# A decoder block whose loops are written out and whose row maxima go straight into the query stack

## The chip, the cores and the metric

The kernel runs as one launch on one core of a Trainium2 chip. The metric is the device time of an execution in microseconds; the time of a kernel is the median of its runs. Beside the runs stands one execution taken by the hardware profiler, from which every row below comes. Five engines run their own instruction streams and meet at semaphores: TensorE (PE), VectorE (DVE), ScalarE (ACT), GpSimd (POOL) and SyncE (SP); DMA copies are issued here by SP and ACT.

## What is computed

A pre-norm decoder block on x of shape [8, 256, 512], in float32. Three residual steps, each on the layer norm of x; from the reference, cut:

```python
# 1. gated delta rule: 16 key heads, 2 value heads each, over two sequences of 512 in the tests' own shape
qkv = conv4(x @ W_qkv.T);  z = x @ W_z.T          # causal depthwise convolution, 4 taps
kk = kk / max(norm(kk), 1e-12)
Sk = k_t . state;  delta = (v_t - Sk) * beta_t     # per token, a scan over the sequence
state = state * decay_t + k_t x delta;  o = q_t . state
y = (rmsnorm(o) * silu(z)) @ W_out.T
# 2. cross-attention over the feature axis: 16 heads of 16 channels (the 256 tokens), 512 targets, 512 sources
dot = q k / sqrt(16);  dot = mask * dot - (1 - mask) * 1e6
out = (softmax(dot) * mask) v
# 3. feed-forward of width 2048
hidden = fwht(silu(x @ W1.T) * (x @ W3.T));  out = hidden @ W2.T     # fwht: Walsh-Hadamard transform
```

Here the batch is 8 and a sequence has 256 tokens, so there are 2048 tokens in all, and step 2 has 8 batches of 16 heads with a 512 by 512 score matrix each.

## The kernel before, in words

Everything runs in one launch, stage behind stage: layer norm and gates, `delta_net` (lines 278 to 1084), `cross_attention` (from 1126), a layer norm, `feed_forward` (from 1788), the store. Each stage is a block in which every engine has a stream written by hand; the order of the instructions on an engine is the order in which its Python code calls them. An `Event` is a semaphore with a count per round (a head's section, an attention unit): `wait(engine, round, i)` waits for the i-th increment of that round, `wait_before` for all of the round before.

In `delta_net` the work is cut into 16 heads (HK) times 4 sections of 512 tokens (NSEC). A section's code projects, convolves (`pj`, L439, the first matmuls of a section's own code; L447 follows), inverts the triangular systems of its chunks and updates the state. `run` (L1006) emits it for PE, ACT and DVE: `head(0)` and `head(15)` are written out, heads 1 to 14 are the body of a hardware loop, `Fori` at L1016. SP's and POOL's streams of this stage are already written out. At the end of a turn of the loop each engine takes a branch back to the loop's start; within it, a wait's value is computed with register instructions (L59).

In `cross_attention` a unit is half the heads (8) of a batch, 16 units in all, two buffers by the half f. The stacked operands `q_stack` and `k_stack` have 128 rows: 64 of data in four pieces, some of the masks, and rows 126 and 127 (R_MAX, R_MAX + 1) of the query stack hold the negated row maxima as a high and a low part, so that one matmul gives masked scores less their row's maximum. A unit has 32 steps (STEPS). At step n of unit u, PE runs pass 2 (`pe_scores`, L1384: keys on the partitions, with all 128 rows), and pass 1 of 30 steps ahead (`pe_pass1`, L1360: only 126 rows, targets on the partitions), from which DVE takes the row maximum (L1614). So almost all of unit u + 1's pass 1 lies inside unit u. ACT takes the exponential of pass 2's scores (L1546) into `probs`, and PE multiplies these with the values (`av`, L1396) one group of four steps later; at step 1 PE also computes the next unit's source values (`pe_source_values`, L1344). Scores have two buffers in each pass, so PE runs at most two steps ahead of DVE or ACT.

Eight steps of pass 1 are a group g of maxima, four groups a unit. When a group's eight columns are full, PE turns them (`pe_turn_max`) into an 8 by 128 tile `turn`, ACT writes the high part of the negated maxima (`act_max`, L1493), DVE the low part. Then ACT issues two DMAs of 8 rows of 512 bytes into a DRAM tensor `row_maxima` (`act_max_out`, L1504), and later one that brings them back into the two rows of the query stack (`act_max_in`, L1510). For unit u + 1, groups 0, 1 and 2 are negated at steps 11, 19 and 27 of unit u, sent out at 13, 21 and 29, and brought in at 20, 28 and (group 2) step 4 of unit u + 1; group 3 has steps 3, 5 and 12. `act_max` waits until the copies to DRAM of the group before have landed (event `mw`), since they read the tile that it writes. `pe_scores` waits at step 0 for the copies of groups 0 and 1 and at step 16 for 2 and 3 (events `mr0`, `mr1`, by the parity of the group). The code of a unit is emitted by `batches` (L1193): units 0, 1, 14 and 15 are written out, units 2 to 13 are a loop over six batches on PE, ACT and DVE.

SP feeds the attention's stacks by way of DRAM (`stack`) and copies mask rows into them (L1255). In `feed_forward` PE's and POOL's streams are written out, SP's loads, ACT's slices (L1896 and L1903) and DVE's groups (L1920 to L1927) are loops.

Of the kernel before, what the change touches and what calls it, by code (L numbers as in the profile page):

```python
# [277 lines left out]
def delta_net(nc, y_all, xh, xl, w_d, conv_w, cols, lmask, half_mask, beta, decay_rows):  # L278
# [10 lines left out]
    with ExitStack() as ctx:  # L289
# [716 lines left out]
        def run(eng, prologue, section, epilogue):  # L1006

            def head(hk, first, last):
                for bp in range(NSEC):
                    prev = (hk, bp - 1) if bp else None if first else (hk - 1, NSEC - 1)  # L1010
                    nxt = (hk, bp + 1) if bp < NSEC - 1 else None if last else (hk + 1, 0)
                    section(eng, Section(hk, bp), bp, hk, prev, nxt, first, not last)

            prologue(eng)
            head(0, True, False)
            with eng.Fori(1, HK - 1) as hk:  # L1016
                head(hk, False, False)
            head(HK - 1, False, True)
            epilogue(eng, Section(HK - 1, NSEC - 1), HK - 1)
# [106 lines left out]
def cross_attention(nc, x_all, cols, a, down_parts):  # L1126
# [6 lines left out]
    with ExitStack() as ctx:  # L1133
# [42 lines left out]
        max_d = nc.dram_tensor("row_maxima", [2, 2, 8, P], F32).ap()  # L1176
# [7 lines left out]
            s1=STEPS, rm=STEPS, mt=4, mxh=4, mxl=4, mr0=32, mr1=32, mw=128, sw=64, s2=STEPS, ex=STEPS,  # L1184
# [8 lines left out]
        def batches(eng, start, unit):  # L1193

            start(eng)
            for f in range(2):
                unit(eng, f, 0, f, True, True)
            with eng.Fori(1, BATCH - 1) as b:
                for f in range(2):
                    unit(eng, b * 2 + f, b, f, True, True)  # L1200
            for f in range(2):
                unit(eng, (BATCH - 1) * 2 + f, BATCH - 1, f, f == 0, False)
# [171 lines left out]
        def pe_scores(pe, u, f, n):  # L1374

            if n % 16 == 0:
                E["mr0"].wait(pe, u, n + 15)
                E["mr1"].wait(pe, u, n + 15)
# [108 lines left out]
        def act_max(act, u, g):  # L1487
            E["mt"].wait(act, u, g)
            if g == 0:
                E["mw"].wait_before(act, u)  # L1490
            else:
                E["mw"].wait(act, u, 32 * g - 1)
            act.activation(mxh[:, :], turn[0:8, 0:P], ACT.Copy, scale=-1.0).then_inc(E["mxh"].sem, 1)  # L1493

        def act_max_out(act, u, g):
# [3 lines left out]
            if g >= 2:  # L1499
                E[f"mr{g % 2}"].wait(act, u, 15)  # L1500
            else:
                E[f"mr{g % 2}"].wait_before(act, u)
            for i, part in enumerate((mxh, mxl)):
                act.dma_start(max_d[g % 2, i], part[:, :].bitcast(F32)).then_inc(E["mw"].sem, 16)  # L1504

        def act_max_in(act, u, f, g):

            E["mw"].wait(act, u, 32 * g + 31)
            h0 = 4 * (g % 2) + g // 2
            act.dma_start(qs[f][R_MAX:R_MAX + 2, h0:h0 + 3:2, :].bitcast(F32),  # L1510
                          max_d[g % 2].rearrange("o (h q) t -> o h (q t)", h=2)).then_inc(E[f"mr{g % 2}"].sem, 16)
# [13 lines left out]
        def act_start(act):  # L1525
# [3 lines left out]
            for g in range(3):  # L1529
                act_max(act, 0, g)  # L1530
                act_max_out(act, 0, g)
                if g < 2:
                    act_max_in(act, 0, 0, g)

        def act_unit(act, u, b, f, has1, has2):
            for n in range(STEPS):
# [14 lines left out]
                if n == 4:  # L1551
                    act_max_in(act, u, f, 2)
                elif n == 3:
                    act_max(act, u, 3)
                elif n == 5:
                    act_max_out(act, u, 3)
                elif n == 12:
                    act_max_in(act, u, f, 3)
                elif n in (11, 19, 27) and has1:
                    act_max(act, u + 1, n // 8 - 1)  # L1560
                elif n in (13, 21, 29) and has1:
                    act_max_out(act, u + 1, n // 8 - 1)
                elif n in (20, 28) and has1:
                    act_max_in(act, u + 1, 1 - f, n // 8 - 2)
# [223 lines left out]
def feed_forward(nc, x_all, xh, xl, wd_hi, wd_lo, wd_in, load_down, a):  # L1788

    with ExitStack() as ctx:  # L1790
# [19 lines left out]
        def _(sp):  # L1810
# [10 lines left out]
            with sp.Fori(1, GROUPS) as g:  # L1821
                load(g, False)
# [65 lines left out]
        def _(act):  # L1888
# [15 lines left out]
            slices(0)  # L1904
            with act.Fori(1, GROUPS * NW) as r:
# [3 lines left out]
        def _(dve):  # L1909
# [19 lines left out]
            group(0)  # L1929
            with dve.Fori(1, GROUPS) as g:  # L1930
# [163 lines left out]
```

## Time and profile before

| | |
|---|---|
| median of 3 runs | 4286.8 us (4286.59 to 4287.48) |
| profiled execution, its own time | 4285.89 us |
| its span | 4284.1 us |
| PE busy | 3929.7 us (92%) |
| DVE busy | 2938.0 us (69%) |
| ACT busy | 2431.1 us (57%) |
| POOL busy | 630.9 us (15%) |

Busy times leave out register, branch, semaphore and DMA-issuing instructions. The 1.8 us between the span and the execution's own time lie around the span. In the profile, the delta heads run to about 2880 us, the attention's units from about 3023 to 3681, the feed-forward from 3740 to 4273. The granted clock is TensorE's, as a share of its upper level.

### The profile page before, as it was taken

What the parts mean: (1) busy time and instruction counts of PE and PEld (TensorE: products, weight loads), DVE (VectorE), ACT (ScalarE), POOL (GpSimd) and SP (SyncE); (2) the same over time, 40 slices, a digit from 0 to 9 for tenths busy, and PEclk for the clock granted to TensorE, in tenths of its full rate; (3) what the DMA queues carried; (4) which work ended last, traced back from release to release, by engine and by line L of the source; (5) the groups of instructions that cost most, each with busy time, mean ns of one, the idle gap of its engine ahead of it and who ended that gap; (6) DMA issues with size and microseconds to landing.
All of it is one profiled execution on the core that took longest, in us unless ns stands there. A gap on an engine that the chain in (4) does not pass through costs nothing. (4 is left out here: it accounts for less than half of the span.)

```text
span 4284.1 us, 75444 instructions
## 1 busy us (share of the span) xinstructions
PE 3929.7 (92%) x26288; PEld 2918.3 (68%) x26288; DVE 2938.0 (69%) x5022; ACT 2431.1 (57%) x4813; POOL 630.9 (15%) x585
## 2 busy tenths in 40 slices
PE   3899999999999999999999999995798989699998
PEld 2677777777777777777777777773444444488886
DVE  3788888887887878888888888884555555422222
ACT  2677677776676767767677767762345454411111
POOL 0000000000000000000000000002346554400110
PEclk8999999999999999999999999997899999899999
DMA  2010111010100101011010110002656665210001
GB/s 77 16 43 26 34 36 34 26 39 20 38 31 26 43 17 44 26 34 36 16 44 26 34 36 33 27 16 58 106 99 108 105 113 90 81 43 10 20 15 40
DMA packets 156748, 188.82 MB, mean 44 GB/s; under 512 B 13340, under 2 KB 97052, under 8 KB 156348
## 3 DMA queue, kind: packets, MB, share of 16 engines
q1 hardware_dynamic: 153916, 182.62, 18.1%
q8 instruction: 229, 3.75, 0.4%
q10 hardware_dynamic: 2432, 1.05, 0.2%
q14 instruction: 171, 1.40, 0.1%
HBM read 151.31 MB, written 30.15 MB: 42 GB/s over the span
## 5 line engine op out<-in xcount | busy, mean ns | idle before, releaser
L406 PE MATMUL pj<-xh,w_hi 128*128 128x512 f32 x1536 | 684.1, 445 | 16.8 <-DVE w_lo L745 16.5
L406 PE MATMUL pj<-xh,w_lo 128*128 128x512 f32 x1536 | 607.4, 395 | 0.0
L406 PE MATMUL pj<-xl,w_hi 128*128 128x512 f32 x1536 | 601.0, 391 | 0.0
L1056 POOL TENSOR_TENSOR silu_z<-silu_z,exp_z 128x512 f32<-128x512 f32 x128 | 185.2, 1468 | 2643.6 <-ACT exp_z L632 2643.6
L1614 DVE TENSOR_REDUCE row_max<-s 128x1 f32<-128x512 f32 x512 | 340.8, 686 | 281.6 <-PE s L1360 278.4
L1546 ACT ACTIVATE probs<-s 128x512 f32<-128x512 f32 x512 | 293.1, 595 | 325.2 <-PE s L1384 321.1
L406 PEld LDWEIGHTS pj<-xh,w_hi 128*128 128x128 f32 x1536 | 291.0, 189 | 65.6 <-DVE w_lo L745 17.0
L406 PEld LDWEIGHTS pj<-xh,w_lo 128*128 128x128 f32 x1536 | 288.7, 188 | 66.0
L406 PEld LDWEIGHTS pj<-xl,w_hi 128*128 128x128 f32 x1536 | 292.2, 190 | 50.1 <-issue 14.8
L1384 PE MATMUL s<-q_stack,k_stack 128*128 128x512 f32 x512 | 251.9, 494 | 72.6 <-DMA q_stack<-row_maxima 68.3
L811 DVE SCALAR_TENSOR_TENSOR conv_v<-conv_in,conv_w_section,conv_v 128x512 f32<-128x512 f32 x384 | 287.8, 750 | 10.7 <-ACT conv_v L615 1.6
L612 ACT ACTIVATE conv_in<-pj 128x512 f32<-128x512 f32 x256 | 153.8, 601 | 209.6 <-PE pj L406 95.0
L686 ACT ACTIVATE t_and_u<-tp 128x512 f16<-128x512 f32 x320 | 190.9, 597 | 121.4 <-PE tp L499 120.5
L835 DVE TENSOR_TENSOR_SCAN decays<-decays,beta_diag 128x386 f32<-128x386 f32 x256 | 243.7, 953 | 0.0
L1360 PE MATMUL s<-k_stack,q_stack 126*128 126x512 f32 x512 | 228.6, 449 | 16.0 <-DMA k_stack<-mask_stack 9.2
L623 ACT ACTIVATE exp_z<-pj 128x512 f32<-128x512 f32 x128 | 76.4, 597 | 276.7 <-PE pj L406 276.7
L462 PE MATMUL pj<-wo_hi,u_final 128*128 128x512 f32 x512 | 224.1, 438 | 5.4 <-ACT u_final L661 5.2
L891 DVE TENSOR_TENSOR x_all<-x_all,pj 128x512 f32<-128x512 f32 x256 | 174.0, 684 | 79.2 <-PE pj L462 78.2
L1384 PEld LDWEIGHTS s<-q_stack,k_stack 128*128 128x128 f32 x512 | 98.4, 193 | 181.9 <-ACT probs L1546 90.6
L462 PE MATMUL pj<-wo_lo,u_final 128*128 128x512 f32 x512 | 202.3, 395 | 0.0
L899 DVE TENSOR_TENSOR v_tok<-v_tok,delta_first 128x512 f32<-128x512 f32 x128 | 88.6, 692 | 165.5 <-ACT delta_first L718 151.9
L1920 DVE TENSOR_TENSOR f_silu<-f_lin,f_silu 128x512 f32<-128x512 f32 x64 | 44.1, 689 | 230.2 <-PE f_lin L1851 230.2
(257 smaller groups left out, 9925.5 us busy)
## 6 DMA issues: line engine op xcount, KB each, us to landing
w_raw<-in_w_in SPq DMA_DIRECT2D x128, 256.0 KB, 6.2
decays<-decay_by_head SPq DMA_DIRECT2D x64, 512.0 KB, 3.8
decays<-decay_by_head SPq DMA_DIRECT2D x64, 256.0 KB, 5.1
q_stack<-qk_parts SPq DMA_DIRECT2D x128, 128.0 KB
k_stack<-qk_parts SPq DMA_DIRECT2D x128, 128.0 KB
f_raw<-in_f_w SPq DMA_DIRECT2D x32, 256.0 KB, 2.6
x_all<-in_x SPq DMA_DIRECT2D x4, 1024.0 KB, 9.9
source<-in_ctx SPq DMA_DIRECT2D x8, 512.0 KB
```

Of the source, the lines that this page charges most:

```text
L406: mm = pe.matmul(pj[j % 2][:, :], a[:, j, k * P:(k + 1) * P], b[:, k, bp * WIN:(bp + 1) * WIN], start=(n == 0), stop=(n == 3 * KT - 1))
L462: mm = pe.matmul(pj[i % 2][:, :], a[p][:, i * P:(i + 1) * P], b[:, p, :], start=(n == 0), stop=(n == 3 * PV - 1))
L612: act.activation(cin[j % 2][:, :, TAPS - 1:], pj[j % 2][:, :].rearrange("p (b t) -> p b t", b=2), ACT.Copy)\
L686: act.activation(half_pair(c, lv), tu_bank[c][:, :].rearrange("p (a n i) -> p a n i", a=2, i=1 << lv), ACT.Copy)\
L811: dve.scalar_tensor_tensor(out=out, in0=cin[j % 2][:, :, tap:tap + SEQ], scalar=conv_t[:, j * TAPS + tap:j * TAPS + tap + 1], in1=out, op0 ...
L835: dve.tensor_tensor_scan(dec[:, i, :], dec[:, i, :], beta_diag[:, i, :], 0.0, ALU.mult, ALU.add).then_inc(E["dec"].sem, 1)
L891: dve.tensor_tensor(y_all[:, 4 * bp + i, :], y_all[:, 4 * bp + i, :], pj[i % 2][:, :], ALU.add).then_inc(E["yadd"].sem, 1)
L1056: pool.tensor_tensor(sz[p][:, :], sz[p][:, :], ez[p][:, :], ALU.mult).then_inc(E["sz"].sem, 1)
L1360: pe.matmul(s1[n % 2][:, :], qs[f][0:R_MAX, h, tt * P:(tt + 1) * P], ks[f][0:R_MAX, h, :], start=True, stop=True).then_inc(E["s1"].sem, 1)
L1384: pe.matmul(s2[n % 2][:, :], ks[f][:, h, st * P:(st + 1) * P], qs[f][:, h, :], start=True, stop=True).then_inc(E["s2"].sem, 1)
L1546: act.activation(pt[:, n % RP, :], s2[n % 2][:, :], ACT.Exp).then_inc(E["ex"].sem, 1)
L1614: dve.reduce_max(mx[g % 2][:, i:i + 1], s1[n % 2][:, :], AX_X).then_inc(E["rm"].sem, 1)
```

## The change

Three loops (delta heads, attention batches, and in the feed-forward the three loops on SP, ACT and DVE) become Python loops, so that their bodies stand in the stream once for each turn, and every wait is on a constant. The row maxima no longer pass through DRAM: the new `act_max_rows` stands at the steps at which `act_max_out` stood, and issues four DMAs, one for each part (high, low) and each half of the tile's eight rows. Each reads four rows of 512 bytes and writes one row of 2 KB of the query stack. The steps that brought the maxima in (20, 28, 4 and 12) go, with the DRAM tensor and the event `mw`; `act_max` waits instead for the four copies of the group before, counted on `mr0` or `mr1`, which now count 64 a group. In the built program PE's stream grows from 5088 to 13975 rows (equal neighbours counted once), ACT's from 1165 to 4212, DVE's from 1251 to 3908; SP's falls from 684 to 658, POOL's stays.

```diff
--- before.py
+++ after.py
@@ -1012,10 +1012,8 @@
                     section(eng, Section(hk, bp), bp, hk, prev, nxt, first, not last)
 
             prologue(eng)
-            head(0, True, False)
-            with eng.Fori(1, HK - 1) as hk:
-                head(hk, False, False)
-            head(HK - 1, False, True)
+            for hk in range(HK):
+                head(hk, hk == 0, hk == HK - 1)
             epilogue(eng, Section(HK - 1, NSEC - 1), HK - 1)
 
         def load_weights(sp, hk, pieces):
@@ -1173,7 +1171,6 @@
         h_buf = [m.sb(f"had_buf{i}", [P, FC * HC]) for i in range(2)]
         h_hi, h_lo = (m.sb(n, [P, FC * HC], F32R) for n in ("had_hi", "had_lo"))
         parts_d = nc.dram_tensor("qk_parts", [2, 2, 2, P, HID], F32).ap()
-        max_d = nc.dram_tensor("row_maxima", [2, 2, 8, P], F32).ap()
         s2 = [m.ps(f"s2_{i}") for i in range(2)]
         s1 = [m.ps(f"s1_{i}") for i in range(2)]
         av = [m.ps(f"av{e}") for e in range(2)]
@@ -1181,7 +1178,7 @@
         E = {n: m.event("x_" + n, k) for n, k in dict(
             tn=2, src=32, mb=16, mr4=16, mbq=1, mval=2, mhi=2, mhs=2, mst=2,
             pq=1, pk=1, pv=1, full=2, hi=2, lo=2, vsb=1, vz=2, st0=16 * 10, st1=16 * 10,
-            s1=STEPS, rm=STEPS, mt=4, mxh=4, mxl=4, mr0=32, mr1=32, mw=128, sw=64, s2=STEPS, ex=STEPS,
+            s1=STEPS, rm=STEPS, mt=4, mxh=4, mxl=4, mr0=128, mr1=128, sw=64, s2=STEPS, ex=STEPS,
             av=SETS, oc=2, dt=1, rc=1, rt=1, rx=1, mix=3, o=1, x=1, hw0=16, hw1=16, hp=1, hc=1, hb=8, hhi=1, hlo=1, hst=32).items()}
         loaded, zeroed, ones_in, blank, blank_odd = (m.sem("x_" + n) for n in ("loaded", "zeroed", "ones_in", "blank", "blank_odd"))
         block = ctx.enter_context(nc.Block())
@@ -1193,13 +1190,8 @@
         def batches(eng, start, unit):
 
             start(eng)
-            for f in range(2):
-                unit(eng, f, 0, f, True, True)
-            with eng.Fori(1, BATCH - 1) as b:
-                for f in range(2):
-                    unit(eng, b * 2 + f, b, f, True, True)
-            for f in range(2):
-                unit(eng, (BATCH - 1) * 2 + f, BATCH - 1, f, f == 0, False)
+            for u in range(UNITS):
+                unit(eng, u, u // 2, u % 2, u < UNITS - 1, u < UNITS - 2)
 
         @block.sync
         def _(sp):
@@ -1374,8 +1366,8 @@
         def pe_scores(pe, u, f, n):
 
             if n % 16 == 0:
-                E["mr0"].wait(pe, u, n + 15)
-                E["mr1"].wait(pe, u, n + 15)
+                E["mr0"].wait(pe, u, 4 * n + 63)
+                E["mr1"].wait(pe, u, 4 * n + 63)
             if n >= 2:
                 E["ex"].wait(pe, u, n - 2)
             else:
@@ -1487,28 +1479,20 @@
         def act_max(act, u, g):
             E["mt"].wait(act, u, g)
             if g == 0:
-                E["mw"].wait_before(act, u)
+                E["mr1"].wait_before(act, u)
             else:
-                E["mw"].wait(act, u, 32 * g - 1)
+                E[f"mr{1 - g % 2}"].wait(act, u, 64 * (g // 2 if g % 2 == 0 else g // 2 + 1) - 1)
             act.activation(mxh[:, :], turn[0:8, 0:P], ACT.Copy, scale=-1.0).then_inc(E["mxh"].sem, 1)
 
-        def act_max_out(act, u, g):
+        def act_max_rows(act, u, f, g):
 
             E["mxh"].wait(act, u, g)
             E["mxl"].wait(act, u, g)
-            if g >= 2:
-                E[f"mr{g % 2}"].wait(act, u, 15)
-            else:
-                E[f"mr{g % 2}"].wait_before(act, u)
+            h0 = 4 * (g % 2) + g // 2
             for i, part in enumerate((mxh, mxl)):
-                act.dma_start(max_d[g % 2, i], part[:, :].bitcast(F32)).then_inc(E["mw"].sem, 16)
-
-        def act_max_in(act, u, f, g):
-
-            E["mw"].wait(act, u, 32 * g + 31)
-            h0 = 4 * (g % 2) + g // 2
-            act.dma_start(qs[f][R_MAX:R_MAX + 2, h0:h0 + 3:2, :].bitcast(F32),
-                          max_d[g % 2].rearrange("o (h q) t -> o h (q t)", h=2)).then_inc(E[f"mr{g % 2}"].sem, 16)
+                for j in range(2):
+                    act.dma_start(qs[f][R_MAX + i:R_MAX + i + 1, h0 + 2 * j, :].bitcast(F32).rearrange("r (q t) -> r q t", t=P),
+                                  part[4 * j:4 * j + 4, :].bitcast(F32)).then_inc(E[f"mr{g % 2}"].sem, 16)
 
         def act_out(act, u, e):
             E["av"].wait(act, u, 4 * e + 3)
@@ -1528,9 +1512,7 @@
                     act_part(act, u, i)
             for g in range(3):
                 act_max(act, 0, g)
-                act_max_out(act, 0, g)
-                if g < 2:
-                    act_max_in(act, 0, 0, g)
+                act_max_rows(act, 0, 0, g)
 
         def act_unit(act, u, b, f, has1, has2):
             for n in range(STEPS):
@@ -1548,20 +1530,14 @@
                     act_down_weights(act, u)
                 if n in (11, 14) and has2:
                     act_part(act, u + 2, n // 14)
-                if n == 4:
-                    act_max_in(act, u, f, 2)
-                elif n == 3:
+                if n == 3:
                     act_max(act, u, 3)
                 elif n == 5:
-                    act_max_out(act, u, 3)
-                elif n == 12:
-                    act_max_in(act, u, f, 3)
+                    act_max_rows(act, u, f, 3)
                 elif n in (11, 19, 27) and has1:
                     act_max(act, u + 1, n // 8 - 1)
                 elif n in (13, 21, 29) and has1:
-                    act_max_out(act, u + 1, n // 8 - 1)
-                elif n in (20, 28) and has1:
-                    act_max_in(act, u + 1, 1 - f, n // 8 - 2)
+                    act_max_rows(act, u + 1, 1 - f, n // 8 - 1)
             if not has1:
                 act_out(act, u, 1)
 
@@ -1818,7 +1794,7 @@
             load(0, True)
             for g in range(2, GROUPS):
                 load_down(sp, g)
-            with sp.Fori(1, GROUPS) as g:
+            for g in range(1, GROUPS):
                 load(g, False)
 
         @block.gpsimd
@@ -1901,8 +1877,7 @@
                         E["down"].wait_before(act, r)
                     act.activation(h_hi[c % 2][:, :], hid[:, :], ACT.Copy).then_inc(E["hhi"].sem, 1)
 
-            slices(0)
-            with act.Fori(1, GROUPS * NW) as r:
+            for r in range(GROUPS * NW):
                 slices(r)
 
         @block.vector
@@ -1926,8 +1901,7 @@
                     for t in range(4):
                         dve.tensor_tensor(x_all[:, 4 * w + t, :], x_all[:, 4 * w + t, :], acc[t][:, :], ALU.add)\
                            .then_inc(E["out"].sem, 1)
-            group(0)
-            with dve.Fori(1, GROUPS) as g:
+            for g in range(GROUPS):
                 group(g)
 
 
```

Two places show what moves. The first is on PE, at the end of a delta head: the end of the loop's body in the kernel before, where L579 and L581 update a state with `b_t` and `v_tok`, and L1016 is the loop itself.

```order
L579 MATMUL xp<-b_t,v_tok 128x256
L581 MATMUL xp<-b_t,v_tok 128x128
L579 MATMUL xp<-b_t,v_tok 128x256
L581 MATMUL xp<-b_t,v_tok 128x128
L1016 REGISTER_ALU
L1016 COMPARE_AND_BRANCH
```

The branch goes back to the body's first rows, which on PE are these, the register instruction of L59 being the value of a wait:

```order
L59 REGISTER_ALU [waits ln1_rstd_done]
L439 MATMUL pj<-consts,conv_v 128x128 [waits ln1_hi_done]
L439 MATMUL pj<-consts,conv_v 128x128 x3
L439 MATMUL pj<-consts,conv_v 128x128 [waits ln1_hi_done]
L439 MATMUL pj<-consts,conv_v 128x128 x3
```

In the changed kernel, on PE between any two heads, the next head's first convolution follows at once:

```order
L579 MATMUL xp<-b_t,v_tok 128x256
L581 MATMUL xp<-b_t,v_tok 128x128
L439 MATMUL pj<-consts,conv_v 128x128 [waits ln1_hi_done,ln1_rstd_done]
L439 MATMUL pj<-consts,conv_v 128x128 x3
L439 MATMUL pj<-consts,conv_v 128x128 [waits ln1_hi_done]
L439 MATMUL pj<-consts,conv_v 128x128 x3
```

The two register rows and the branch are gone from between the heads, and nothing else has moved there. The second place is on ACT in the attention, steps 19 to 21 of a unit in the kernel before: L1493 negates group 1 of the next unit, L1510 brings in group 0, and L1504 sends group 1 out.

```order
L1493 ACTIVATE neg_max_hi<-turn 8x128 [waits x_mw,x_mt]
L1517 ACTIVATE av_out<-av 128x512 [waits x_av]
L1546 ACTIVATE probs<-s_0 128x512 [waits x_av,x_s2]
L1510 DMA q_stack<-row_maxima 2x2x512 [waits x_mw]
L1546 ACTIVATE probs<-s_1 128x512 [waits x_s2]
L1504 DMA row_maxima<-neg_max_hi 8x128 [waits x_mr1,x_mxl,x_mxh]
L1504 DMA row_maxima<-neg_max_lo 8x128
```

In the changed kernel, on ACT at the steps 27 to 29, which have the same pattern for group 2 (the lines have shifted: L1485 is the negation, L1528 the exponential, L1494 the new copies):

```order
L1485 ACTIVATE neg_max_hi<-turn 8x128 [waits x_mr0,x_mt]
L1528 ACTIVATE probs<-s_0 128x512 [waits x_av,x_s2]
L1528 ACTIVATE probs<-s_1 128x512 [waits x_s2]
L1494 DMA q_stack<-neg_max_hi 1x4x128 [waits x_mxl,x_mxh]
L1494 DMA q_stack<-neg_max_hi 1x4x128
L1494 DMA q_stack<-neg_max_lo 1x4x128 x2
```

The copy from DRAM has gone from its step, the four copies stand where the two to DRAM stood, and the negation waits for `mr0` or `mr1` where it waited for `mw`.

## Rows read from the trace of the kernel before

**Rows 1.** Windows: us; PE, PEld, DVE, ACT, POOL busy; clock; DMA share; GB/s.

```profile
295.00:2751.00 2456.00, 2370.60 (x18257) 1850.58 (x18256) 2032.37 (x3473) 1725.29 (x3473) 161.52 (x113) 1.00 0.10 32
3023.00:3681.00 658.00, 589.55 (x2814) 309.43 (x2815) 374.49 (x637) 330.64 (x646) 342.49 (x349) 0.94 0.56 98
3740.00:4273.00 533.00, 528.31 (x2284) 428.76 (x2283) 131.90 (x192) 78.13 (x127) 55.27 (x55) 1.00 0.08 22
```

**Rows 2.** Waits, delta loop: who waited for what; total us, times, longest.

```profile
PE pj L439 <- issue: 12.8, 13, 1.4
PE ms L447 <- issue: 11.4, 13, 1.2
...
ACT square L657 <- issue: 30.2, 13, 2.5
```

**Rows 3.** Timeline of PE at L439: start, us, operation, idle before.

```profile
209.50 0.93 PE L439 MATMUL pj<-consts,conv_v 128*128 128x128 f32 x7
252.88 0.93 PE L439 MATMUL pj<-consts,conv_v 128*128 128x128 f32 x7
...
469.72 0.76 PE L439 MATMUL pj<-consts,conv_v 128*128 128x128 f32 x5 [1.15 <-issue]
...
2576.74 0.76 PE L439 MATMUL pj<-consts,conv_v 128*128 128x128 f32 x5 [0.70 <-issue]
...
2709.03 0.93 PE L439 MATMUL pj<-consts,conv_v 128*128 128x128 f32 x7
...
2838.52 0.82 PE L439 MATMUL pj<-consts,conv_v 128*128 128x128 f32 x6
```

**Rows 4.** Waits in the attention: total us, times, longest.

```profile
PE s L1384 <- DMA q_stack<-row_maxima: 68.3, 15, 8.9
```

**Rows 5.** Timeline of PE at three unit boundaries: an even, an odd, the last.

```profile
3405.19 0.47 PE L1384 MATMUL s<-q_stack,k_stack 128*128 128x512 f32 x1 [2.72 <-DMA q_stack<-row_maxima]
...
3410.68 0.48 PE L1384 MATMUL s<-q_stack,k_stack 128*128 128x512 f32 x1
...
3448.74 0.77 PE L1384 MATMUL s<-q_stack,k_stack 128*128 128x512 f32 x1 [5.56 <-DMA q_stack<-row_maxima]
...
3455.09 0.48 PE L1384 MATMUL s<-q_stack,k_stack 128*128 128x512 f32 x1
...
3655.32 0.47 PE L1384 MATMUL s<-q_stack,k_stack 128*128 128x512 f32 x1 [0.55 <-ACT probs L1546]
...
3657.42 0.73 PE L1384 MATMUL s<-q_stack,k_stack 128*128 128x512 f32 x2
```

**Rows 6.** Windows behind the first and the last of these boundaries, columns as in rows 1.

```profile
3405.20:3410.70 5.50, 5.50 (x29) 3.40 (x29) 1.29 (x2) 1.08 (x2) 2.09 (x2) 0.69 0.72 166
...
3655.30:3657.40 2.10, 2.08 (x12) 0.82 (x12) 1.60 (x3) 1.08 (x2) 0.00 (x0) 1.00 0.03 8
```

**Rows 7.** Timeline of ACT and its DMA issues (ACTq), an odd unit's end.

```profile
3434.34 0.33 ACTq L1504 DMA_DIRECT2D row_maxima<-neg_max_lo  x1
3435.41 1.09 ACT L1546 ACTIVATE probs<-s 128x512 f32<-128x512 f32 x2 [1.15 <-PE s L1384]
...
3440.51 0.27 ACT L1493 ACTIVATE neg_max_hi<-turn 8x128 fp32r<-8x128 f32 x1 [0.47 <-DMA row_maxima<-neg_max_lo]
...
3440.70 0.60 ACTq L1510 DMA_DIRECT2D q_stack<-row_maxima  x1
...
3441.87 0.36 ACTq L1504 DMA_DIRECT2D row_maxima<-neg_max_lo  x1
3442.49 1.09 ACT L1546 ACTIVATE probs<-s 128x512 f32<-128x512 f32 x2 [0.48 <-PE s L1384]
```

**Rows 8.** One line's issues, L1255 on SP: ns smallest, median, largest.

```profile
L1255 SPq DMA_DIRECT2D q_stack<-mask_stack x32: 660/661/693, 2981.0 to 3617.3; - x32
```

**Rows 9.** DMA queues, 3177 to 3629 us: packets, MB, share of 16 engines.

```profile
q1 hardware_dynamic: 26919, 47.57, 62.0%
...
q14 instruction: 7, 0.06, 0.0%
```

## The prediction

> **What bounds the kernel now.** Read first the page's slices, to see where PE's busy digit falls (in the attention alone, and the granted clock's with it), then the busy time by stage [rows 1]: in the delta loop PE works 2370.6 of 2456 us, in the attention 589.6 of 658 at a mean granted clock of 0.94, in the feed-forward 528.3 of 533. So PE is the bound in all three, and an edit is worth what it takes out of PE's gaps or gives back to PE's clock. In the feed-forward 4.7 us are idle in all, so the loops written out there (SP, ACT, DVE; PE's code was straight) are priced at nothing: PE's own work covers them, and without that cover 4.7 us is all that could change. Next, the waits [rows 2, 4]: in the delta loop 13 gaps each before L439 and L447 on PE and L657 on ACT that wait for nothing the profile shows, one per turn of the loop; in the attention 15 waits of the first score of a unit for the row maxima, 68.3 us in all.
>
> **Delta heads: the seam of the loop.** Per turn PE shows one gap of about 1 us before the head's first projection, 12.8 over 13 times, and one of 0.9 before its second group, 11.4 over 13; ACT shows 30.2, or 2.3 each [rows 2]. They stand at the same instant, so they may not be added up; the loss is read from how far apart the heads start. The section starts (L439) do that [rows 3]. Heads 1 to 13 start at 469.72 ... 2576.74: (2576.74 - 469.72)/12 = 175.59 us for a head that ends with the branch. A head without one, pieced from three sections on straight code: from head 14's last section to the third of head 15, 2838.52 - 2709.03 = 129.49, and head 0's third section, 252.88 - 209.50 = 43.38; together 172.87. The difference, 2.71 us, is near the 2.3 to 2.5 that ACT shows. The branch is taken 13 times: 13 x 2.71 = 35.3, so **-35.3**. Bounds: 24.2, what PE itself shows idle (12.8 + 11.4), and 35.3. I take the longer, as it is measured from start to start. What is late next is nothing new: within a head PE waits only by tenths.
>
> **Row maxima: the wait at a unit's start.** The path now: PE turns the eight maxima, ACT negates them (L1493), two copies go to DRAM (L1504), and after they have landed a third (L1510) brings them into the stack. In an odd unit that third copy goes out at 3440.70, issue 0.60, and the score that needs it starts at 3448.74 [rows 5, 7]: 7.4 us after the issue. PE had been ready 5.56 us before. In an even unit the wait is 2.72. Of the 68.3 us [rows 4] 8.9 (the longest) is the start of unit 0, which leaves 59.4 on 14 boundaries; the last, where the maxima were early, still shows 0.55 us for the probabilities [rows 5]. Of the change, groups 0 and 1, which the first score needs, are then copied straight at steps 13 and 21. Group 1's are issued from about 3434.0 on (where now the copies to DRAM stand), some 9 us before PE is ready at 3448.74 - 5.56 = 3443.18. How long a copy from SBUF to SBUF takes no row shows. Bounds: the copy to DRAM lands in time for L1493 at 3440.51, 5.8 us after its issue ended at 3434.67; the copy from DRAM takes 7.4. Both are in time. I take 5.8, as it too reads SBUF rows of one partition each. The gain is 59.4 - 14 x 0.55 = **-51.7**.
>
> **The clock behind the wait.** In the 5.5 us behind an even boundary, after 2.72 us of idle PE, the granted clock is 0.69, a mixture of the lower level (1.2 GHz) and the upper (2.4). At the last boundary, after 0.55 us idle, it stays 1.00 [rows 6]. From the first score to the third it takes 3410.68 - 3405.19 = 5.49 us (even), 3455.09 - 3448.74 = 6.35 (odd), and 3657.42 - 3655.32 = 2.10 in the last unit [rows 5], which has no source values to compute. These are 16 records of L439's shape; at full clock seven of those take 0.93 and six 0.82 [rows 3], so 0.11 each and 1.76 in all, which makes 3.86 at the upper level. Six boundaries are like the first row and save 1.63, eight like the second and save 2.49: 9.8 + 19.9 = **-29.7**. Bounds: 0, if some other idle stretch keeps the clock low, and -29.7; I take the latter, since the last boundary is the nearest row.
>
> **Start of the attention.** The 8.9 us there is a chain of copies from the first unit's preparation. One leg goes, but the third group's copy is then awaited at step 3. I take **-3**, between 0 and -8.9.
>
> **What the new copies cost.** Per group ACT issues four in place of two and one. Now L1504 takes 0.33, two of them at most 0.66, L1510 takes 0.60 [rows 7]. The new form, four partitions into one row, has no row. Bounds for one: 0.33 and 0.66, what SP pays for the mask's copy into the same stack [rows 8]. I take 0.33, as source and queue are L1504's. Behind the issue stands the next exp, which PE's next score but one waits for. Room ahead of it: from 3434.67 to 3435.41, 0.74, at step 21 (taken for steps 5 and 13 too), and from 3442.23 to 3442.49, 0.26, at step 29. Two more copies are 0.66: hidden three times, late by 0.4 at step 29, in 15 units 6; with what doesn't quite hide, **+8**. The copies from DRAM that go (L1510) lay beside an exp and give nothing. Then a new wait: L1493 needs its tile free, so it now waits until the four copies of the group before have landed. At step 27 it waited 0.47 for the two; the four end their issue some 0.6 later, so 0.5 x 15, **+8**; behind it in ACT's queue stands the next exp, and behind that PE. At step 3 of a unit the same wait is new: copies issued until about 3442.9, landed at 3448.7, while step 3, without the boundary wait, comes near 3447.5; about 1 us at 7 odd boundaries, **+7**; at even ones the copies are issued earlier and nothing is late.
>
> **Sum.** -35.3 - 51.7 - 29.7 - 3 + 8 + 8 + 7 = -96.7. On the profiled execution's 4285.9: 4189.2; the median of the runs is 0.9 above it, so **4190**. Its own range, from a start gain of 8.9 and no cost in the copies (4163) to the delta gain at its lower bound and the costs doubled (4224): 4163 to 4224.
>
> **Rivals.** (A) *The four issues cost 0.66 each.* Then 2.64 stands where 0.66 stood: beyond the room, 3 x 1.24 + 1.72 = 5.4 us a unit, of which PE's second score buffer hides about 0.55 a group (the wait for the exp that a boundary shows [rows 5]); 3.2 x 15 = 49 instead of the 6: 4233. For it: SP's rows into the same tile. Against: L1510, on ACT's own queue, took 0.60 for twice the bytes of two of the new copies.
> (B) *Landing.* L1493 comes six steps, some 7 us, behind the issue of the group before, at every group. If the new copies land in 7.4 us and not in 5.8, it is 1.6 later four times a unit, less 0.74 of room three times: 4.2 x 15 = 63: 4253, and the boundary wait is just not back. For it: the attention's main queue already fills 62% of the sixteen engines [rows 9], and ACT's copies go through the same ones. The Trainium skill, *DMA: Bandwidth & Descriptors*, "Why a DMA increments its semaphore by 16 and not by 1", lets a copy use as many engines as the largest number up to 16 that divides the slowest dimension of both sides, the lowest-numbered ones: eight for the copy to DRAM, two for the copy from it, four for each new one. By that rule four rows of a group queue on each of the four engines instead of two on eight, and the landing would lie nearer the slower end, at B's time; the rows of before show the two ends and nothing between.
> (C) *Slower: straight code has to be fetched.* Twelve attention units that ran out of a loop now stream their instructions while the transfers fill the engines. In the window of the looped units the main queue takes 62% and the one queue of instructions that shows carries 7 packets [rows 9]. If each unit stalls four times as the seam does, 4 x 2.71 x 12 = 130, which outweighs the 96.7: 4190 + 130 = 4320. It decides from about three stalls a unit. Against it: units 0, 1, 14 and 15 are straight now, and at the boundary 14 to 15 PE waits 0.55 for the exp and nothing else [rows 5]. The Trainium skill, *Runtime: NRT & Kernel Launch*, "Instruction fetch mechanics", has sequential code prefetched and mostly hidden, and only a taken branch to a place outside the window stall; rows 2 and 3 agree with it for the branch (2.71 us), and for straight code amid busy transfers only the last units speak.
> (D) *The head's seam is not the branch's*: the heads' gap stays, only the attention gains: 4190 + 35 = 4225. Against: heads 0 and 15 show no such gap.
>
> **How the numbers follow.** Forecast 0.51, A 0.18, B 0.17, D 0.07, C 0.07. The range 4150 to 4258 takes in the forecast, A, B and D, and at its foot that the copies' waits vanish and the clock stays up through the attention (0.94 to 1.00 on 658 us is at most 40, most of it counted above); outside are C and the tails. A difference under 0.2% (8.6 us) cannot be told from none: faster 0.91, within 0.02, slower 0.07.
>
> **What would show it.** Delta: section starts of heads 1 to 13 at 172.9 us, no unexplained gap before L439, L447 and L657. Maxima: PE's first score waits under 1 us and for the exp, the granted clock behind the boundary 1.00, first to third score 3.9 us. Costs: the new DMA issue on ACT near 0.3 (A: 0.66); idle before the negation about 1 us at steps 27 and 3 (B: 2 to 3 at every group). C: unexplained gaps on PE inside units. I would be wrong if the wait moves to the negation, or if the clock falls for a reason other than the boundary's idle.

## The result, and the profile after

The changed kernel's median is 4272.2 us (4269.2 to 4281.9 in 10 runs) against 4284.7 for the kernel before (10 runs): a ratio of 0.9975, interval 0.9966 to 0.9985. It is faster, by 12 us where 97 were forecast, and it lies above the range. The profiled execution took 4269.9 us, 16.0 less than that of before, and the section starts of its trace say where these come from. In this table a stretch (us) runs from one first instruction to the next.

| stretch | before | after | |
|---|---|---|---|
| to the start of head 1 (L439) | 295.4 | 296.2 | +0.8 |
| heads 1 to 14 | 2456.2 | 2420.8 | -35.4 |
| to pass 1's first score | 235.3 | 236.7 | +1.4 |
| to the first score of unit 0 | 36.3 | 28.8 | -7.5 |
| to the first score of unit 15 | 632.1 | 657.4 | +25.3 |
| to the end of the span | 628.8 | 628.2 | -0.6 |

The delta heads gave what was forecast for them. The start of the attention gave more than forecast. Its units, for which a gain of 58 us was forecast, got 25 us longer.

The delta heads first. On PE's timeline at L439 (start, us, operation) the starts of heads 2, 13 and 14 answer to [rows 3], and no row says that PE sat idle before them:

```profile
469.05 0.93 PE L439 MATMUL pj<-consts,conv_v 128*128 128x128 f32 x7
...
2371.05 0.93 PE L439 MATMUL pj<-consts,conv_v 128*128 128x128 f32 x7
...
2544.05 0.93 PE L439 MATMUL pj<-consts,conv_v 128*128 128x128 f32 x7
```

From head 2 to head 14 it is (2544.05 - 469.05)/12 = 172.92 us a head, where 172.87 had been pieced together. The waits for nothing before L439, L447 and L657 [rows 2] are gone from the list of waits.

Now the attention. The windows of units 0 to 14, before and after (us; PE, PEld, DVE, ACT, POOL busy; granted clock; DMA share; GB/s), show that PE's mean clock did not rise, and that of the 25.3 us only 5.1 are work of PE:

```profile
3023.20:3655.30 632.10, 566.01 (x2690) 299.03 (x2691) 371.56 (x632) 312.56 (x612) 328.28 (x334) 0.94 0.58 101
```

```profile
2982.50:3639.90 657.40, 571.13 (x2691) 292.72 (x2690) 376.45 (x633) 306.58 (x612) 326.44 (x334) 0.94 0.59 98
```

The waits of the changed kernel between 2980 and 3645 us (total, times, longest) answer to [rows 4]:

```profile
ACT neg_max_hi L1485 <- DMA q_stack<-neg_max_lo: 54.5, 16, 12.2
...
PE s L1376 <- ACT probs L1528: 71.6, 68, 6.2
PE s L1376 <- DMA q_stack<-neg_max_lo: 9.6, 5, 2.4
```

The 68.3 us in which PE waited for maxima are down to the 9.6 of the last row, and these belong to the exponentials as well: four of the five are first scores after 2.3 us of idle, and group 1's copies had landed by then (for unit 7 the negation that waits for them ran at 3294.70, the score started at 3299.07). In place of the 68.3 us ACT's negation waits 54.5 us for the new copies, 20.3 of them in and before unit 0 and 34.2 before the 14 boundaries, and PE waits 71.6 us for ACT's exponentials, where it had waited 2.2 in the kernel before. The new copies' line, all its issues (ns: smallest, median, largest), answers to the bounds of [rows 7, 8]:

```profile
L1494 ACTq DMA_DIRECT2D q_stack<-neg_max_hi x128: 580/580/1178, 2963.4 to 3645.4; - x128
L1494 ACTq DMA_DIRECT2D q_stack<-neg_max_lo x128: 580/580/1293, 2965.2 to 3646.6; - x128
```

So an issue takes 0.58 us where 0.33 was taken. How that and the landing meet at a boundary is seen on ACT and its DMA issues at the end of unit 9 (a row with x2 stands for two):

```profile
3412.53 1.19 ACTq L1494 DMA_DIRECT2D q_stack<-neg_max_hi  x2
3413.74 1.19 ACTq L1494 DMA_DIRECT2D q_stack<-neg_max_lo  x2
...
3422.31 0.27 ACT L1485 ACTIVATE neg_max_hi<-turn 8x128 fp32r<-8x128 f32 x1 [2.91 <-DMA q_stack<-neg_max_lo]
...
3422.98 1.19 ACTq L1494 DMA_DIRECT2D q_stack<-neg_max_hi  x2
3424.20 1.19 ACTq L1494 DMA_DIRECT2D q_stack<-neg_max_lo  x2
3425.43 1.08 ACT L1528 ACTIVATE probs<-s 128x512 f32<-128x512 f32 x2 [1.90 <-issue]
```

The last copy of group 1 is issued by 3414.93, and the negation of group 2 can run at 3422.31, 7.4 us later, after 2.91 us of waiting. Then four issues, 2.4 us, stand before the two last exponentials of the unit. PE's timeline and the windows at the same boundary answer to [rows 5, 6]:

```profile
3423.11 0.50 PE L1376 MATMUL s<-q_stack,k_stack 128*128 128x512 f32 x1 [1.71 <-ACT probs L1528]
...
3426.66 0.47 PE L1376 MATMUL s<-q_stack,k_stack 128*128 128x512 f32 x1 [2.35 <-ACT probs L1528]
...
3432.15 0.48 PE L1376 MATMUL s<-q_stack,k_stack 128*128 128x512 f32 x1
...
3419.60:3426.60 7.00, 3.00 (x15) 0.98 (x14) 3.10 (x6) 2.31 (x5) 0.00 (x0) 1.00 1.01 192
3426.70:3432.10 5.40, 5.40 (x27) 3.23 (x28) 1.29 (x2) 1.08 (x2) 0.00 (x0) 0.68 1.07 127
```

PE waits 1.71 us before step 30 and 2.35 before the next unit's first score. The wait for the maxima had been 2.72 or 5.56 there. It is idle for 4.0 of 7.0 us, the granted clock behind it is 0.68, and the first score to the third take 5.49 us as before. Of both gains of the boundary, the wait and the clock, the larger part was eaten at the boundary itself; at 3 of the 14 boundaries the clock did stay up, and these two scores took 3.9 us.

### The profile page after: what moved, and what is told of

Same layout as the page of the kernel before. It is cut to its first block and busy times, and to the rows that moved or that the text cites. A ratio compares the mean times of both kernels' runs of the same rounds, so it can differ in the third digit from the quotient of the medians.

```text
span 4268.1 us, 69187 instructions
## 1 busy us (share of the span) xinstructions
PE 3929.3 (92%) x26288; PEld 2913.3 (68%) x26288; DVE 2955.0 (69%) x5022; ACT 2419.0 (57%) x4813; POOL 635.6 (15%) x585
## 5 line engine op out<-in xcount | busy, mean ns | idle before, releaser
L1528 ACT ACTIVATE probs<-s 128x512 f32<-128x512 f32 x512 | 287.2, 592 | 311.2 <-PE s L1376 285.5
L1376 PE MATMUL s<-q_stack,k_stack 128*128 128x512 f32 x512 | 251.9, 494 | 85.4 <-ACT probs L1528 73.3
L1376 PEld LDWEIGHTS s<-q_stack,k_stack 128*128 128x128 f32 x512 | 99.3, 195 | 216.2 <-ACT probs L1528 151.7
L1895 DVE TENSOR_TENSOR f_silu<-f_lin,f_silu 128x512 f32<-128x512 f32 x64 | 44.1, 689 | 228.9 <-PE f_lin L1827 228.9
```

What stands on the lines that cost most here:

```text
L1376: pe.matmul(s2[n % 2][:, :], ks[f][:, h, st * P:(st + 1) * P], qs[f][:, h, :], start=True, stop=True).then_inc(E["s2"].sem, 1)
L1528: act.activation(pt[:, n % RP, :], s2[n % 2][:, :], ACT.Exp).then_inc(E["ex"].sem, 1)
```

## The experiments

Three theories stood at the start. I: the gain was eaten by ACT's issues. L: by the negation's wait for the copies to land. S: by straight code in the attention, that is rival C. The first four runs tell S from the others and price the parts. "Units" below is the stretch from the first score of unit 0 to that of unit 15, from the window of the profile.

**Delta heads alone** (before, with the one loop at L1016 written out):

```diff
-            head(0, True, False)
-            with eng.Fori(1, HK - 1) as hk:
-                head(hk, False, False)
-            head(HK - 1, False, True)
+            for hk in range(HK):
+                head(hk, hk == 0, hk == HK - 1)
```

> The kernel before with the delta heads alone written out. Theory I (the gain was eaten by ACT's issues of the four copies), theory L (eaten by the negation's wait for the copies to land) and theory S (eaten by straight code in the attention) all take the delta stage's 34.6 us for real: about 4250 (0.992 of before), heads 172.9 us apart, the attention's units as before (632 us from the first score of unit 0 to that of unit 15). If it is nearer 4285, part of the 34.6 us is given back behind the delta stage.

4249.6 us, ratio 0.9924 (0.9907 to 0.9940): 35 us less, and its units take 626.4, no more than before (6 less in this execution, where the clock stayed up behind two of the 14 boundaries). Nothing of the delta gain is given back behind the stage.

**The other loops alone** (before, with the attention's batches and the feed-forward's three loops written out as in the change):

> The kernel before with the attention's batches and the feed-forward's loops written out, the maxima still by way of DRAM. I and L: within 6 us of before, units as before within 3 us, boundary waits for the copy from DRAM still there (about 68 us in all). S: straight code costs some 1.7 us in each of 14 units, so about 20 us slower (4305).

4285.4 us, ratio 1.0002 (0.9993 to 1.0012). The units take 631.4 us, and the wait for the maxima is still whole:

```profile
PE s L1379 <- DMA q_stack<-row_maxima: 72.1, 15, 9.6
```

S falls: written out, these loops cost and gain nothing that shows beside the interval of some 4 us either way.

**The maxima alone** (before, with only the part of the diff on `act_max`, `act_max_rows` and `pe_scores`):

> The kernel before with the row maxima alone moved straight into the stack, all loops kept. I and L: the attention as in the changed kernel, 7.5 us gained at its start and some 25 lost in its units, so about 4302 (1.004 of before). S: the maxima's move gains what was forecast for it, 60 us or more: about 4225.

4309.9 us, ratio 1.0060 (1.0043 to 1.0077), units 660.9. That is 8 us above what I and L said, since the units lose 29 us and not 25, and far from S. The negation waits for its copies here too, 54.3 us. So the change is, to within 3 us, the sum of a gain of 35 us in the delta heads and a net loss of 25 by the way the maxima travel.

**Two copies a group.** The changed kernel with the eight heads of a half in another order in the stacks, so that the two heads of a group lie side by side and one copy takes all eight rows of a part. SP's copies and the two passes' indices follow the order.

```diff
-            h0 = 4 * (g % 2) + g // 2
+            h0 = 2 * (g % 2) + QD * (g // 2)
             for i, part in enumerate((mxh, mxl)):
-                for j in range(2):
-                    act.dma_start(qs[f][R_MAX + i:R_MAX + i + 1, h0 + 2 * j, :].bitcast(F32).rearrange("r (q t) -> r q t", t=P),
-                                  part[4 * j:4 * j + 4, :].bitcast(F32)).then_inc(E[f"mr{g % 2}"].sem, 16)
+                act.dma_start(qs[f][R_MAX + i:R_MAX + i + 1, h0:h0 + 2, :].bitcast(F32).rearrange("r h (q t) -> r (h q) t", t=P),
+                              part[:, :].bitcast(F32)).then_inc(E[f"mr{g % 2}"].sem, 16)
```

> The changed kernel with the heads of a half side by side in the stack, so that a group's maxima are two copies of eight rows of 512 bytes in place of four of four rows. I: ACT's issue of a group falls from 2.3 to 1.2 us; from the boundary and the steps behind 5, 13 and 21 some 1.2 + 0.6 + 0.5 us a unit go, 14 units, and a part of the clock behind the boundary: 4272 - 32 to 4272 - 50, about 4230. L: the landing counts from the last issue, so only the 1.2 us that it ends sooner are gained at step 27: 4272 - 16, about 4255. S: no change.

4189.1 us, ratio 0.9778 (0.9761 to 0.9794): 83 us under the changed kernel, more than I's 32 to 50, five times L's. An issue is a little dearer, but there are two of them:

```profile
L1493 ACTq DMA_DIRECT2D q_stack<-neg_max_hi x64: 627/627/1228, 2964.3 to 3567.7; - x64
```

```profile
3413.47 0.47 PE L1376 MATMUL s<-q_stack,k_stack 128*128 128x512 f32 x1 [0.83 <-ACT probs L1527]
...
3417.38 0.48 PE L1376 MATMUL s<-q_stack,k_stack 128*128 128x512 f32 x1
...
3413.50:3417.40 3.90, 3.90 (x29) 2.60 (x29) 1.29 (x2) 1.09 (x2) 3.76 (x5) 1.00 0.15 43
2982.20:3562.80 580.60, 543.55 (x2692) 285.29 (x2690) 373.25 (x633) 310.53 (x612) 328.45 (x334) 0.98 0.67 112
```

The first two rows are PE's first and third score behind a boundary, the windows that boundary's and the units'. With 0.83 us of idle in front of it the clock stays at the upper level, and from the first to the third score it is 3.91 us; the forecast had 3.86 for it. At 4 of the 14 boundaries it fell all the same, behind 1.2 us of idle. What I missed in its 32 to 50 us is seen against the next run, step by step. The boundary (1.2 us a unit) and the clock behind it (1.35, so 19 us where I had up to 18) came as counted. The steps behind 5, 13 and 21 gave 2.0 us a unit and not 1.1, and step 29 gave 0.9, or 14 us, which only L had, since the negation waits less when the copies before it are issued sooner. So this run holds I's gain and L's together.

**The order of the heads, with four copies** (control of the run above):

> The changed kernel with the heads of a half side by side in the stack, as in the run with two copies a group, but with the four copies kept. I (ACT's issues) and L (landing): nothing gained, 4272 within 6 us, units of about 42 to 45 us. A rival for the run with two copies, that it was the layout (SP's copies into the stack landing in longer pieces) that gained: below 4230.

4277.9 us, ratio 0.9978 (0.9965 to 0.9990), units 664.2, 7 more than in the changed kernel. The layout gains nothing; making two copies of the four does: 664.2 - 580.6 = 83.6 us in the units. Each of the two also holds twice the rows; where the negation of step 27 still waits for them, they have landed 4.9 to 7.4 us behind their issue, against 5.6 to 8.8 in the changed kernel.

**Two pairs of tiles.** The changed kernel with `neg_max_hi` and `neg_max_lo` in two buffers, so that a negation waits for the copies of the group before last:

```diff
-            if g == 0:
-                E["mr1"].wait_before(act, u)
+            if g < 2:
+                E[f"mr{g}"].wait_before(act, u)
             else:
-                E[f"mr{1 - g % 2}"].wait(act, u, 64 * (g // 2 if g % 2 == 0 else g // 2 + 1) - 1)
-            act.activation(mxh[:, :], ...
+                E[f"mr{g % 2}"].wait(act, u, 63)
+            act.activation(mxh[g % 2][:, :], ...
```

> The changed kernel with two pairs of tiles for the negated maxima, by the parity of the group, so that the negation waits for the copies of the group before last, long landed. L: the 54.5 us of the negation's waits go and nothing takes their place: 4272 - 50, about 4222. I: the waits go, but the four issues stay; step 29's score comes some 1.8 us earlier in 12 units and unit 0 by some 10, and the boundary still shows 2.4 us of idle PE and the low clock behind it: about 4245.

4226.8 us, ratio 0.9868 (0.9851 to 0.9884): 45 us under the changed kernel, nearer L's figure than I's. The negation waits for no copy any more. The boundary is still 2.6 us long in every unit, and behind 6 of 14 boundaries the first score to the third still take over 5 us. Both theories hold a part. The clock is not settled by this wait alone: PE is idle for 1.94 to 1.99 us before the first score at every one of the 14. The first scores of units 1 and 2, and the windows behind them:

```profile
3023.49 0.50 PE L1376 MATMUL s<-q_stack,k_stack 128*128 128x512 f32 x1 [1.95 <-ACT probs L1528]
...
3065.29 0.47 PE L1376 MATMUL s<-q_stack,k_stack 128*128 128x512 f32 x1 [1.99 <-ACT probs L1528]
...
3023.50:3028.90 5.40, 5.40 (x28) 2.95 (x29) 1.38 (x2) 1.19 (x2) 1.00 (x1) 0.68 0.68 166
3065.30:3069.20 3.90, 3.90 (x28) 2.60 (x29) 1.29 (x2) 1.08 (x2) 0.00 (x0) 1.00 1.10 218
```

**Two pairs of tiles, and group 2 late.** Its copies go from step 29 to step 1 of the next unit:

```diff
-                if n == 3:
+                if n == 1:
+                    act_max_rows(act, u, f, 2)
+                elif n == 3:
                     act_max(act, u, 3)
...
-                elif n in (13, 21, 29) and has1:
+                elif n in (13, 21) and has1:
```

> The run with two pairs of tiles, and group 2's four copies issued at step 1 of the next unit (where ACT waits for PE's source values) in place of step 29. I: nothing stands before the last exponentials of a unit any more; the boundary's 3.0 us falls to 1.2, the clock behind it stays up (1.5 + 0.4 us), 14 times, so some 50 us under the run with two pairs of tiles: about 4195. L: no further gain over that run.

4224.1 us, ratio 0.9862 (0.9845 to 0.9878): a miss for I by 29 us. It is the time that L gave, but not for L's reason. The boundary did what I expected (1.19 us to the first score, 3.91 from it to the third, at nearly every unit), which is 29 us in the units, but in the odd units 4.4 us came back between steps 7 and 10. The rows of ACT's issues in unit 3 show it:

```profile
3103.80 1.19 ACTq L1494 DMA_DIRECT2D q_stack<-neg_max_hi  x2
3105.02 1.37 ACTq L1494 DMA_DIRECT2D q_stack<-neg_max_lo  x2
...
3110.18 1.72 ACTq L1494 DMA_DIRECT2D q_stack<-neg_max_hi  x2
3111.93 1.98 ACTq L1494 DMA_DIRECT2D q_stack<-neg_max_lo  x2
3113.96 1.09 ACT L1529 ACTIVATE probs<-s 128x512 f32<-128x512 f32 x2 [4.01 <-issue]
```

The four copies of group 3, at step 5, now follow close behind those of group 2 and take 3.7 us in place of 2.4; in even units they take the usual 2.4. Of the four, the first and the last take 0.58 as ever, the second and the third 1.11 and 1.37 (ns: smallest, median, largest of each part's two):

```profile
L1494 ACTq DMA_DIRECT2D q_stack<-neg_max_hi x2: 580/848/1115, 3110.2 to 3110.8; - x2
L1494 ACTq DMA_DIRECT2D q_stack<-neg_max_lo x2: 581/977/1373, 3111.9 to 3113.3; - x2
```

SP's issues of its ten copies into the stacks end in unit 3 at 3111.4, 8.6 us after its first score and while ACT issues; in unit 2 they end 4.9 us after the first score. ACT's own two sets stand equally close in both: group 2's from 1.0 and group 3's from 7.4 us behind the first score.

**Group 3 at step 9** in place of step 5, else as the last:

```diff
-                elif n == 5:
+                elif n == 9:
                     act_max_rows(act, u, f, 3)
```

> The run with two pairs of tiles and group 2 at step 1, with group 3's four copies issued at step 9 in place of step 5. There, in odd units, ACT's issues at step 5 took 0.86 to 0.99 us in place of 0.58 and held the exponentials back 4 us, which is where the forecast for that run failed. If what stretches them is that they stand close behind the four of step 1 and behind SP's twelve copies of that moment, they take 0.58 at step 9, the steps 7 to 9 of odd units give back 4.4 us 7 times: 4224 - 30, about 4194. If ACT's issues are slow whenever the engines are full, they stretch at step 9 too and nothing is gained.

4195.2 us, ratio 0.9798 (0.9781 to 0.9814), as expected. The four issues take their usual time there and stand beside PE's next queries, where ACT waits anyway:

```profile
3111.14 1.19 ACTq L1494 DMA_DIRECT2D q_stack<-neg_max_hi  x2
3112.36 1.19 ACTq L1494 DMA_DIRECT2D q_stack<-neg_max_lo  x2
3114.46 1.09 ACT L1529 ACTIVATE probs<-s 128x512 f32<-128x512 f32 x2 [2.78 <-PE s L1376]
```

So the same four copies, issued in a place with room, cost some 30 us less. ACT's own copies close behind each other did not by themselves stretch the issues of the run before, as they stood just as close in its even units; what its odd units have besides is SP's copies at that moment. Whether these alone would do it, no run shows.

**Two copies and two pairs of tiles**, and **both with group 2 late**:

> Two copies a group and two pairs of tiles, group 2 at step 29 as in the changed kernel. From the run with two copies (4189): the landing wait goes, 1.4 us in 7 to 8 units and 9 us in unit 0, about 4169; the fastest run (4163) then owes 6 us to moving group 2's copies.

4166.4 us, ratio 0.9731 (0.9715 to 0.9748), 3 below the expected 4169. With two copies the second pair of tiles is worth 23 us, where with four it was 45; with two pairs of tiles, where no landing is waited for, two copies in place of four are worth 60.

> Two copies a group, two pairs of tiles and group 2 issued at step 1 together. From the run with two copies (4189) the negation's wait at step 27 goes (1.4 us in 7 units), unit 0's 9 us, and 0.5 us at each boundary: about 4164. If the landing and not the issue is what is left, it gains more; if something else bounds the boundary, less than 10.

4163.1 us, ratio 0.9720 (0.9704 to 0.9737): 109 us under the changed kernel and the fastest version here; of these, group 2's move gives 3, not the 6 that were expected. Its units take 553.6 us at a mean clock of 1.00:

```profile
2978.90:3532.50 553.60, 535.94 (x2690) 283.97 (x2691) 371.13 (x632) 310.82 (x612) 326.97 (x334) 1.00 0.71 118
```

Where in a unit the parts lie is read from the starts of PE's scores (L1384 before, L1376 after), as means over units 1 to 13, for the boundary and the two scores behind it over all 14 boundaries:

| us a unit, from score to score | before | after | two copies | two tiles | both, late |
|---|---|---|---|---|---|
| 31 to the next unit's 0 | 4.88 | 2.93 | 1.73 | 2.59 | 1.19 |
| 0 to 2 | 6.02 | 5.53 | 4.34 | 4.56 | 3.91 |
| 2 to 9 | 7.37 | 7.60 | 7.33 | 7.57 | 7.33 |
| 9 to 15 | 9.51 | 9.47 | 9.48 | 9.47 | 9.64 |
| 15 to 29 | 12.79 | 14.53 | 12.81 | 14.53 | 12.80 |
| 29 to 30 | 1.68 | 3.09 | 2.39 | 1.69 | 1.69 |
| all of unit 0 | 39.1 | 50.0 | 44.1 | 40.2 | 37.7 |

## Why the prediction was wrong, point by point

**The gains were there.** Delta heads: 35.3 forecast, 35.4 measured, 35 in the run of this part alone (the heads that the prediction calls 1 to 13 are 2 to 14; the sum is the same). The start of the attention: 3 forecast, 7.5 measured, inside its bounds. The boundary's wait and clock, 51.7 + 29.7: the table's last column has them, (4.88 - 1.19) x 14 = 51.7 and (6.02 - 3.91) x 14 = 29.5, in a kernel whose copies cost next to nothing.

**The step that failed is "What the new copies cost".** It put 8 + 8 + 7 = 23 us on the units. Without the copies' cost they would have taken 632.1 - 51.7 - 29.7 = 550.7; they took 657.4, so the copies cost 107. (The fastest version's units, 553.6, come within 3 us of the 550.7.) The prediction's own sign of being wrong came about, the wait moved to the negation. Two of its values were taken from the cheap end of their bounds, for a likeness of source and queue.
- *The issue.* 0.33 was taken; it is 0.58, near the other end (0.66). Four are 2.4 us, where the room was 0.74 and 0.26. At steps 5, 13 and 21, where two more copies were to hide, they cost 0.2 + 1.7 us a unit (the stretches 2 to 9 and 15 to 29 of the table), 27 us in 14 units. At step 29, where 0.4 was expected, PE stands idle 2.35 us, in the very place where the wait for the maxima had been: the boundary kept 2.93 - 1.19 = 1.7 us of it, 24 in all, and behind 11 of the 14 boundaries the lower clock stayed, 5.53 - 3.91 = 1.6 us on average, 23 in all. The mistake there is not the size alone: the gain at the boundary was booked apart from the cost at step 29, though both stand before the same score.
- *The landing.* 5.8 was taken. In the boundary shown it is 7.4; at the boundary before it the copies end their issue at 3374.13 and the negation runs at 3379.88, 5.75 us. Over the 14 boundaries it is 5.6 to 8.8 us, and the negation of step 27 waits 1.1 to 4.4, where 0.5 more than the 0.47 of before was taken. The stretch from 29 to 30 shows its price, 3.09 - 1.68 = 1.4 us in 13 units, 18 in all, and unit 0 shows 8 more between its scores 2 and 9, where the negation of group 3 waits 8.0 us. With the issue's parts this is 100 of the 107. The term "+7" at step 3 did not come: with the boundary as long as it stayed, the copies have landed by then (with two pairs of tiles, which take the wait away, 2 to 9 is the same 7.6).

**The rivals.** A (issues of 0.66) and B (landing of 7.4) both came about in part: A at 0.58, B at one of the four groups and not at every one. The negation waits at step 27 of units 0 to 13. At step 19 it comes 4.6 to 5.1 us behind the end of the issue before it and waits for no copy, and neither does it at steps 3 and 11, save once in unit 0. The forecast gave each a chance of its own, as if only one could be, and so the range ended at the dearer of the two, 4258. Both price the same instruction, a copy from SBUF to SBUF that the trace of before does not show, and with both it is 4190 + 43 + 63 = 4296, above the measured 4272. A range that took them in together would have held it. C (straight code) fell with the run of the other loops, 0.7 us from before. D (the seam not the branch's) fell with the run of the heads alone.

The Trainium skill, *DMA: Bandwidth & Descriptors*, "Why a DMA increments its semaphore by 16 and not by 1", by which four rows make a copy use four engines, would have the landing nearer the slow end; with that, 9 of the 14 landings before step 27 agree (6.8 us or more), the 5.75 and four more do not, nor do the copies before step 19, which are in within 5.1. The Trainium skill, *DMA: Bandwidth & Descriptors*, "Issuing engines are not separate DMA queues", calls the time that a sequencer takes to issue a DMA usually small beside the DMA itself. For one copy the traces agree, 0.58 us beside a landing of 5.6 to 8.8. Four in a row are 2.4 us ahead of an exponential that PE waits for, and that was not small here: two copies in place of four were worth 83 us, and 60 where no landing is waited for.

## What to carry to other kernels

A copy's issue is time of the engine that issues it: count the copies, take the price of an unknown form from the dear end, and lay it against the room in front of that engine's next instruction on which the bounding engine waits. A gain at a wait and a cost just ahead of the same wait are one term, not two, and where the lower clock hangs on that wait it hangs on the cost as well. Rivals that price the same unseen instruction are not exclusive: the range must hold them together.

## What the runs showed of the hardware

- A copy from four partitions of 512 bytes to one row takes ACT 0.58 us to issue, from eight partitions to one row 0.63, and eight rows to DRAM [rows 7] took 0.33 to 0.36. In these three the price follows the form more than the bytes.
- With eight such issues within some 10 us and SP issuing the last of its ten copies into the same stacks beside the second four, two of these four stretched, to between 0.96 and 1.37 us; with the same eight, but SP's ten done 1.5 us or more before, they stayed at 0.58.
- In the changed kernel four copies landed 5.6 to 8.8 us after their last issue before step 27, and within 5.1 us before step 19.
- The granted clock stays at 1.00 behind 0.83 us of idle PE, and shows 0.68 behind a boundary where PE stood idle 1.71 and then 2.35 us. In between, the idle before the first score does not decide it: with two pairs of tiles it is 1.94 to 1.99 us at all 14 boundaries, and the clock fell behind 6 of them; with two copies it fell behind 4 of the 8 with 1.2 us.
